# A transformer layer with FP4-rounded feed-forward weights: normalised gate and up values written to their final place, another assignment of the rounding, and new instruction orders

### Which function is being tuned?

```python
x = x + autocorrelation(layernorm(x), ctx)   # FFT correlation of 16 heads, top-4 lags, softmax, rolled V, Wo
x = x + attn(layernorm(x))                   # q and k normalised by row, q * sum(k * v), W_out
x = x + ffn(layernorm(x))

def fp4_quant_dequant(x):                    # blocks of 16 along the last dimension
    scale = max(max|block| / 6, 1e-12)
    return nearest_of(0, .5, 1, 1.5, 2, 3, 4, 6)(|x| / scale) * sign(x) * scale
def fp4_linear(x, w):                        # w_gate, w_up: 1408 x 512; w_down: 512 x 1408
    return fp4_quant_dequant(x) @ fp4_quant_dequant(w).T
ffn(x) = fp4_linear(silu(fp4_linear(x, w_gate)) * fp4_linear(x, w_up), w_down)
```

### What was edited?

Normalised gate and up values are written by N straight to `wgu`, and every later step of those pieces reads and writes `wgu` in place. A slot of `raw` therefore waits only for N before it is loaded again. W of a gate or up piece now writes runs of 64 contiguous values. The kinds of the pieces change (kinds P and Q, VectorE's W, from 10 pieces to 8; K stays at 4; D from 1 to 2; O and U from 2 to 3), all four order strings and the order of the loads change, both groups of idle matmuls (`fill104`, `fill212`) are gone, and `sums`, `wsh_raw` and a copy of the four indicator columns live in PSUM instead of SBUF. Piece 14, whose matmuls M14 stood ahead of `gu0`, is now rounded on GpSimd.

```diff
-KINDS = "PQQQOQQQKPKQOKQDK"
+KINDS = "PQDQOKOQKQQQPUKDK"
...
-    piece0 piece1 first rows piece2 late piece3 piece4 piece5 piece6 wk piece7 piece8 wq piece9 wv piece10 piece11
-    wo piece12 piece13 wkk wqq wvv piece14 wout piece15 piece16
+    piece0 piece1 first piece2 rows piece3 late piece4 wk piece5 piece6 wq piece7 wv piece8 piece9 piece10 piece11
+    wo piece12 wqq wkk piece13 piece14 wvv wout piece15 piece16
...
-    prime ctx@1 pair0@0 M0 M1 fill104@1 biask@2 biasq@1 M2 k xdft@2 ks@0 M3 q M4 biasv@2 corr@1 M5 v wT@0 ab@1 M6
-    ot0@0 ot1 y0@2 y1 pair1@1 M7 xT@1 M9 y2 sdT@0 kk@1 qq@0 M11 norm@1 vv@2 qT@0 kvT@2 t0@0 z@1 M12 pair2@2 t1@0
-    fill212@2 t2@2 t3@1 xq0@0 xq1@2 M14 gu0 gu1 t4@0 t5@5 hT0@7 t6@6 t7@0 t8@7 dn0@5 dn1 dn2 hT1@4 t9@6 t10@0 dn3
-    dn4 dn5
+    prime ctx@1 biask@1 pair0@0 M0 k M1 biasv@2 ks@0 xdft@1 M3 biasq@0 q M4 corr@1 v M6 wT@2 ab@0 y0@2 ot0@1 M7 ot1
+    y1 pair1@0 M9 y2 xT@1 M10 sdT@0 kk@1 qq@2 M11 norm@1 vv@2 qT@1 kvT@2 t0@1 z@0 M12 pair2@2 M13 t1@1 t2@2 t3@1
+    xq0@2 xq1@1 gu0 gu1 t4@0 t5@5 hT0@0 t6@4 t7@7 t8@6 dn0@0 dn1 t9@5 hT1@6 dn2 t10@7 dn3 dn4 dn5
...
-    L0@1 A0 B0 A1 L1@0 sd0 ctx eye warmexp A2 L2@1 L3@0 A3 A4 xn k B4 xdft ks A5 L4@1 A6 L5@0 O4 lags exp L6@1 A7 wT
-    v warmsqrt A8 B8 ot A9 L7@0 B9 L9@1 xT sd1 x0 A10 sdT A11 B10 kk sq0 L11@0 qq sq1 root qT A12 L12@1 B12 t0 O12
-    sd2 t1 a0@1 x1 A13 t2 t3 A14 L14@0 xq0 B13 xq1 A15@0 warmsilu g0 A16 B16 a1@2 g1 t4 hT0 t5 t6 t7 a2@2 hT1 t8 t9
+    A0 ctx L0@0 B0 eye sd0 A1 A2@1 xn A3 L1@0 A4 k L3@1 B4 xdft ks A5 B5 L4@0 warmsqrt A6 L6@1 lags B6 O4 v exp A7
+    wT L7@0 A8 O6 B8 ot A9 L9@0 L10@1 A10 sd1 xT sdT x0 A11 kk L11@1 sq0 qq sq1 root A12 B12 qT L12@0 L13@1 A13 A14
+    t0 B14 sd2 t1 x1 a0@0 t2 t3 xq0 O13 xq1 warmsilu A15@0 g0 A16 B16 a1@2 g1 t4 t5 hT0 t6 a2@2 t7 t8 hT1 t9 warmexp
...
-    R0 C0 V0 R1 C1 V1 statsa0 statsa1 R2 C2 V2 lna0 lna1 R3 C3 R4 C4 V3 lna2 lna3 V4 W0 W1 lna4 lna5 R5 R6 lna6 C5
-    V5 W2 R7 C6 V6 R8 W3 C7 V7 prod0 prod1 spec0 C8 spec1 R9 topk0 topk1 C9 V8 topk2 topk3 topk4 topk5 V9 W5 o0 o1
-    R10 C10 V10 W6 R11 statsb0 statsb1 lnb6 lnb0 lnb1 C11 lnb2 V11 lnb3 lnb4 lnb5 lnb7 R12 C12 W7 W9 R13 V12 norm1
-    norm C13 norm2 norm3 V13 norm4 W11 norm5 kv aT R14 R15 z C14 statsc0 C15 statsc1 R16 lnc6 lnc0 lnc1 r0 V14 c0 v0
-    n0 lnc3 lnc2 C16 lnc4 lnc5 lnc7 s0 d0 m0 V15 V16 W14 S15 T15 u0 r1 c1 v1 n1 s1 d1 m1 u1 r2 c2 v2 n2 s2 d2 m2 out
+    R0 C0 V0 R1 statsa0 statsa1 C1 V1 R2 C2 V2 R3 C3 lna0 lna1 V3 R4 lna2 lna3 C4 lna4 lna5 S2 lna6 V4 W0 T2 R5 C5
+    V5 R6 C6 V6 W1 W3 R7 prod0 prod1 ind spec0 C7 spec1 V7 topk0 R8 topk1 topk2 C8 R9 V8 topk3 topk4 C9 topk5 V9 R10
+    o0 R11 o1 C10 V10 C11 V11 W7 R12 statsb0 statsb1 lnb6 lnb0 lnb1 lnb2 lnb3 lnb4 lnb5 lnb7 C12 W9 V12 R13 W10 R14
+    W11 norm1 norm norm2 norm3 norm4 C13 norm5 V13 C14 kv aT V14 R15 R16 z statsc0 statsc1 W12 lnc6 lnc0 lnc1 r0 c0
+    v0 n0 lnc3 lnc2 C15 lnc4 lnc5 lnc7 s0 d0 m0 V15 S15 T15 C16 V16 u0 r1 c1 v1 n1 s1 d1 m1 u1 r2 c2 v2 n2 s2 d2 m2
+    out
...
-    N0 N1 B1 N2 N3 B2 N4 B3 N5 N6 B5 B6 N7 N8 N9 B7 N10 S8 T8 N11 W4 B11 S10 W8 N12 T10 W10 N13 W12 N14 N15 B14 S13
-    N16 T13 S16 W13 W15 T16 W16
+    N0 N1 N2 N3 B1 N4 B3 N5 N6 W2 S5 N7 T5 N8 B7 N9 N10 B9 S8 B10 N11 T8 B11 N12 N13 N14 B13 S14 W4 W5 N15 W6 W8 T14
+    N16 W13 W14 W15 S16 T16 W16
...
-        sums = sb("sums", [P, 2, HH])
...
-        wsh_raw = sb("wsh_raw", [HEADS, SEQ])
...
+        wsh_raw = early_home[0:HEADS, 144:208]
+        sums = early_home[:, 208:224].rearrange("p (a h) -> p a h", h=HH)
+        ind, nind = early_home[:, 240:242], early_home[:, 242:244]
...
-        def scaled(u):
+        def gate_up(u):
+            return wgu[:, :, u * PCOLS:(u + 1) * PCOLS]
+
+        def values(u):
+            return gate_up(u) if u < NGU else blocks(piece(u))
+
+        def like(u, ap):
+            return ap.rearrange("p (a b) -> p a b", b=PCOLS if u < NGU else QB)
+
+        def each(u, per_block):
...
-                return wgu[:, :, u * PCOLS:(u + 1) * PCOLS].rearrange("p e c -> p c e")
-            return blocks(piece(u))
+                return per_block[:, u, :].unsqueeze(1).broadcast_to([P, QB, PCOLS])
+            nb = piece_width(u) // QB
+            return per_block[:, u, 0:nb].unsqueeze(2).broadcast_to([P, nb, QB])
...
-                        name, value = written(i - NRAW)
-                        sp.wait_ge(s[name], value)
+                        sp.wait_ge(s["pool_norm"], i - NRAW + 1)
...
-            def per_block(values, u):
-                nb = piece_width(u) // QB
-                return values[:, 0:nb].unsqueeze(2).broadcast_to([P, nb, QB])
-
...
-                    pool.tensor_tensor(blocks(piece(i)), blocks(piece(i)), per_block(rcp[:, i, :], i),
+                    nb = piece_width(i) // QB
+                    dst = gate_up(i).rearrange("p e c -> p c e") if i < NGU else values(i)
+                    pool.tensor_tensor(dst, blocks(piece(i)), rcp[:, i, 0:nb].unsqueeze(2).broadcast_to([P, nb, QB]),
...
-                    pool.tensor_tensor(piece(i), piece(i), shape(i),
+                    pool.tensor_tensor(values(i), values(i), like(i, shape(i)),
...
-                    pool.tensor_tensor(piece(i), shape(i), piece(i),
+                    pool.tensor_tensor(values(i), like(i, shape(i)), values(i),
...
-                    pool.tensor_tensor(scaled(i), blocks(piece(i)), per_block(scl[:, i, :], i),
+                    pool.tensor_tensor(values(i), values(i), each(i, scl),
...
-                    act.activation(shape(i), piece(i), ACT.Square, scale=BEND).then_inc(s["act_bend_p"], 1)
+                    act.activation(like(i, shape(i)), values(i), ACT.Square, scale=BEND).then_inc(s["act_bend_p"], 1)
...
-                    act.activation(piece(i), laid(i), ACT.Copy).then_inc(s["act_out"], 1)
+                    act.activation(values(i), like(i, laid(i)), ACT.Copy).then_inc(s["act_out"], 1)
...
-                    act.activation(laid(i), piece(i), ACT.Copy, scale=-1.0).then_inc(s["act_lay"], 1)
+                    act.activation(like(i, laid(i)), values(i), ACT.Copy, scale=-1.0).then_inc(s["act_lay"], 1)
...
-                    data = piece(i) if st == "A" else tokens_part(i)
+                    data = values(i) if st == "A" else tokens_part(i)
+                    bend = bent(st, i, piece_width(i) if st == "A" else data.shape[1])
...
-                    act.activation(bent(st, i, data.shape[1]), data, ACT.Square, scale=BEND)\
+                    act.activation(like(i, bend) if st == "A" else bend, data, ACT.Square, scale=BEND)\
...
-                    step["S", i] = shift(data, bent("A", i, w))
+                    step["S", i] = shift(values(i), like(i, bent("A", i, w)))
...
-                    unshift(data, bent("A", i, w)).then_inc(s["dve_round"], 1)
+                    unshift(values(i), like(i, bent("A", i, w))).then_inc(s["dve_round"], 1)
...
-                    dve.tensor_tensor(scaled(i), blocks(laid(i)), spread(sc, nb, QB),
+                    dve.tensor_tensor(values(i), like(i, laid(i)), each(i, scl),
...
+                elif st == "ind":
+                    dve.wait_ge(ld["late"], 16)
+                    step["ind", 0] = mark(dve.tensor_copy(early_home[:, 240:244], late_sb[:, C_IND:C_IND + 2 * NH]))
...
-                        dve.wait_ge(ld["late"], 16)
-                        dve.tensor_scalar(sdind[:, :], late_sb[:, C_NIND:C_NIND + NH], rs[:, 0:1], negw[:, 0:1],
+                        seen(step["ind", 0])
+                        dve.tensor_scalar(sdind[:, :], nind, rs[:, 0:1], negw[:, 0:1],
...
-                            sums[:, :, :], prod[:, :, :].rearrange("p a (h d) -> p a h d", d=DH), AX_X, ALU.add))
+                            sums, prod[:, :, :].rearrange("p a (h d) -> p a h d", d=DH), AX_X, ALU.add))
...
-                                          sums[:, :, :].unsqueeze(2).broadcast_to([P, 2, NH, HH]),
+                                          sums.unsqueeze(2).broadcast_to([P, 2, NH, HH]),
...
-                        dve.scalar_tensor_tensor(wsh_raw[:, :], lagged[:, TOPK:TOPK + SEQ], -BIG, ex, ALU.is_equal,
+                        dve.scalar_tensor_tensor(wsh_raw, lagged[:, TOPK:TOPK + SEQ], -BIG, ex, ALU.is_equal,
...
-                        dve.tensor_scalar(wsh[:, :], wsh_raw[:, :], exr[:, 0:1], None, ALU.mult)\
+                        dve.tensor_scalar(wsh[:, :], wsh_raw, exr[:, 0:1], None, ALU.mult)\
...
-                        dve.tensor_scalar(rkind[:, :], late_sb[:, C_IND:C_IND + NH], rk, rs[:, 0:1], ALU.mult,
+                        dve.tensor_scalar(rkind[:, :], ind, rk, rs[:, 0:1], ALU.mult,
```

### What did one profiled run look like?

How to read it: one execution, slowest core, us unless ns; L and a number is a source line. 1 busy time by engine, 2 the same in 40 slices (tenths; PEclk the granted TensorE clock), 3 DMA queues, 4 the chain that set the end, 5 groups by cost and what they waited for, 6 DMA issues and landing times.

```text
span 110.2 us, 2501 instructions; the slowest of 8 cores (103.5 to 110.2 us)
## 1 busy us (share of the span) xinstructions
PE 82.5 (75%) x1016; PEld 50.1 (45%) x1016; DVE 74.1 (67%) x140; ACT 60.6 (55%) x95; POOL 68.6 (62%) x48
## 2 busy tenths in 40 slices
PE   4205069399990998769499997988859997689990
PEld 1005026133540355443335355638744996568660
DVE  0366859999999898977998077689802547633501
ACT  5008992384994537993746307536991815138150
POOL 3055573969498277499999999009499803992000
PEclk9999999855997559999955799599995999999999
DMA  1999999999999999999844000000000000000001
GB/s 30 268 248 316 283 345 346 326 328 327 351 355 320 346 300 361 357 354 285 324 122 196 0 0 0 6 0 0 0 6 0 6 6 6 0 6 0 0 6 48
DMA packets 4046, 18.13 MB, mean 164 GB/s; under 512 B 450, under 2 KB 578, under 8 KB 3010
## 3 DMA queue, kind: packets, MB, share of 16 engines
q1 hardware_dynamic: 4036, 17.98, 49.5%
HBM read 17.85 MB, written 0.13 MB: 163 GB/s over the span
## 4 chain that ended last, share of the span: by engine, by line
PE 40%; DVE 32%; DMA 11%; issue 8%; SPq 3%; POOL 3%; ACT 1%; DVEq 0%
PE banks L851 12%; DMA raw<-in_w_gate_up 11%; PE banks L1020 10%; DVE wgu L623 8%; DVE banks L584 7%; PE banks L1055 5%; PE banks L884 4%; PE banks L1043 3%; DVE rcp L614 2%; PE banks L841 2%; POOL raw L422 2%; SPq L402 2%; DVE sdind L715 1%; SPq L404 1%; DVE pbd L733 1%
## 5 line engine op out<-in xcount | busy, mean ns | idle before, releaser
L422 POOL TENSOR_TENSOR raw<-raw,rcp 128x1024 f32<-128x1024 f32 (+1 forms) x17 | 32.0, 1881 | 17.3 <-DVE rcp L614 17.1
L584 DVE TENSOR_REDUCE banks<-raw 128x64 f32<-128x1024 f32 (+1 forms) x17 | 20.0, 1185 | 7.9 <-DMA raw<-in_w_gate_up 7.8
L547 ACT ACTIVATE banks<-raw 128x1024 f32<-128x1024 f32 x12 | 12.2, 1020 | 10.7 <-POOL raw L422 6.5
L532 ACT ACTIVATE vb<-raw 128x1024 bf16<-128x1024 f32 (+1 forms) x16 | 16.2, 1019 | 0.1
L623 DVE TENSOR_TENSOR wgu<-banks,scl 128x1024 f32<-128x1024 f32 x8 | 14.9, 1904 | 0.0
L884 PE MATMUL banks<-vb,plus 128*128 128x512 bf16 x24 | 9.5, 485 | 7.2 <-ACT minus L522 3.9
L1020 PE MATMUL banks<-wgu,wqq 32*64 32x192 f32 (+1 forms) x512 | 11.3, 323 | 1.7 <-issue 1.7
L1020 PEld LDWEIGHTS banks<-wgu,wqq 32*64 32x64 f32 x512 | 10.0, 137 | 3.6 <-issue 3.3
L429 POOL TENSOR_TENSOR raw<-raw,vb 128x1024 f32<-128x1024 f32 (+1 forms) x4 | 7.5, 1886 | 5.0 <-ACT vb L535 4.8
L442 POOL TENSOR_TENSOR raw<-raw,scl 128x1024 f32<-128x1024 f32 (+1 forms) x4 | 6.8, 1714 | 5.6 <-ACT raw L538 5.5
L426 POOL TENSOR_SCALAR vb<-vb 128x1024 bf16<-128x1024 bf16 x8 | 8.4, 1044 | 2.8 <-ACT vb L532 2.3
(11 more groups left out here) (150 smaller groups left out, 140.2 us busy)
## 6 DMA issues: line engine op xcount, KB each, us to landing
raw<-in_w_gate_up SPq DMA_DIRECT2D x11, 512.0 KB, 13.0
raw<-in_w_down SPq DMA_DIRECT2D x5, 512.0 KB, 16.3
w_first<-in_Wk SPq DMA_DIRECT2D x1, 1024.0 KB, 16.1
w_first<-in_Wq SPq DMA_DIRECT2D x1, 1024.0 KB, 20.5
w_first<-in_Wv SPq DMA_DIRECT2D x1, 1024.0 KB, 23.4
wo<-in_Wo SPq DMA_DIRECT2D x1, 1024.0 KB, 18.5
wkk<-in_Wkk SPq DMA_DIRECT2D x1, 1024.0 KB, 18.3
wqq<-in_Wqq SPq DMA_DIRECT2D x1, 1024.0 KB, 20.1
```

The lines of the kernel that those rows point to most:

```text
L422: pool.tensor_tensor(blocks(piece(i)), blocks(piece(i)), per_block(rcp[:, i, :], i), ALU.mult).then_inc(s["pool_norm"], 1)
L532: act.activation(shape(i), piece(i), ACT.Square, scale=BEND).then_inc(s["act_bend_p"], 1)
L547: act.activation(laid(i), piece(i), ACT.Copy, scale=-1.0).then_inc(s["act_lay"], 1)
L584: return mark(dve.tensor_reduce(dst, blocks(data), AX_X, ALU.max, apply_absolute_value=True))
```

### How fast was the old version?

| what | value |
|---|---|
| time, median of 2 executions | 113.46 us (112.75 to 114.17) |
| the profiled execution: its time / its span on the slowest core | 112.35 / 110.2 us |
| TensorE matmul busy | 82.5 us, 75% of the span |
| VectorE busy | 74.1 us, 67% |
| GpSimd busy | 68.6 us, 62% |
| ScalarE busy | 60.6 us, 55% |
| chain of waits, by engine | TensorE 40%, VectorE 32%, DMA 11% |
| HBM read | 17.85 MB |

### What did the forecast say?

VectorE bounds up to about 50 us, then the latency chain through both attention blocks, then the gate, up and down products. Gains of 8.4 us less about 2 us give 113.5 - 6.4, about 107.0 us, range 103.5 to 111.2.

### Faster or slower?

The kernel now needs 6.9% less time.

The changed kernel takes 105.22 us (median of 11 executions, 104.46 to 105.75) against 113.19 us for the kernel before (10 executions): ratio 0.9312, 95% interval 0.9264 to 0.936, about 8 us less. The profiled execution took 104.88 us, with spans from 101.0 to 103.1 us by core (before: 103.5 to 110.2). Executions in which one die was disturbed are left out of every ratio and interval, and where too few are left no interval is given.

A forecast was written before the change was run, and what follows sets the result against it.

The forecast's parts named there:

- Ahead of the correlation, 3.3 us expected: Ahead of the correlation: contiguous scalings at 1.22 instead of 1.90 us, a block maximum moved behind, earlier loads; 3.3 us gained.
- From the correlation to the second layernorm, 0.5 us more gained: Between correlation and second layernorm: TensorE's products are nearly as late as VectorE, so only 0.5 us more is gained.
- The small products sdind 1.3 us and rkind 0.4 us: Small VectorE products: reading the indicator from PSUM instead of SBUF saves 1.3 us in sdind and 0.4 us in rkind.
- TensorE's wait for piece 14 ahead of the gate product, 2.9 us: Ahead of the gate product: with piece 14 rounded on GpSimd the wait goes and the product starts 2.9 us sooner.
- 2 us against it: Set against the gains: about 2 us, as GpSimd has more work and M10, now ahead of sdT, may wait for it.
- its slow case: GpSimd behind: M10, M11 delay attention 5 us; gate product loses 5 us at low clock; about 116 us.

### Why was the prediction right, and which of its steps were not?

The prediction was 107.0 us and the time 105.22 us. The main cause of the 8 us is two small parts of the change that shorten VectorE's instructions on the chain: contiguous scaling of the gate and up pieces (1904 to 1195 ns each; undone alone, it cost 3.1 us) and small operands in PSUM instead of SBUF (undone alone, they cost 3.1 us). With both left out of the changed kernel it took 109.19 us, so together they are worth 4.7 us in it, and the rest of the change brought 3.1 us. Put into the old kernel by themselves, with its orders and idle matmuls, the new layout and the PSUM operands took it from 112.6 to 102.6 us, more than the whole change brought. Part of what they bring comes by TensorE's clock: four products (v of the first attention block; kk, qq and wout, which are k, q and the output of the second) took 13.5 us together on the slowest core before and 7.8 us with the two parts alone. The traces show shorter waits for VectorE ahead of them; that these keep the clock up was not run by itself.

- **Ahead of the correlation, 3.3 us expected, from shorter scalings, a block maximum moved behind it and earlier loads.** Right: the product of the correlation starts 3.7 us sooner on the slowest core, and with the scaling by block put back it started 2.8 us later again. The product with wk began 4.3 us sooner (19.30 instead of 23.63 us), although it still waited 2.39 us for its weights. Missed was pbd, the small VectorE product ahead of the correlation matmuls, which also lost an SBUF operand and went from 1.26 to 0.19 us, another 1.1 us.
- **From the correlation to the second layernorm, 0.5 us more gained.** Wrong, and the largest miss: this stretch went from 12.5 to 14.8 us. The claim was that TensorE's products bound it. What bound it was the new order: the exponential starts 3.6 us behind the lags, behind three other ScalarE instructions and a table load of 1.28 us (before: 1.0 us behind), TensorE then idles 2.16 us, and its next matmuls run at the lower clock, four rounding matmuls among them between the two halves of one product. With the old orders and the two good parts the stretch took 10.2 us, and TensorE had its full clock. Two gains that the prediction missed lie in this stretch as well: the softmax weights' product wsh, whose operand moved to PSUM too, went from 1.44 to 0.26 us, and the v product from 3.60 to 1.95 us. The new order cost more than both.
- **The small products sdind 1.3 us and rkind 0.4 us, by reading PSUM.** Right: sdind went from 1.57 to 0.28 us, the stretch from the statistics of the second layernorm to sdind's transpose from 5.54 to 4.38 us, and rkind from 0.66 to 0.27 us.
- **TensorE's wait for piece 14 ahead of the gate product, 2.9 us.** Right that it goes, wrong in size: from the start of the token transposes to that of the gate product it went from 5.53 to 4.41 us, 1.1 us. The transposes themselves took 3.64 instead of 2.33 us, at the lower clock.
- **2 us against it for GpSimd's work and the rounding matmuls of piece 10, put ahead of sdind's transpose.** The named cause did not show at that size: these matmuls waited 0.4 us for GpSimd. The idle matmuls, which the prediction put only into its slow case, cost about that much: ten of them put back made the kernel 1.7 us faster, since without them the transposes and the first part of the gate product ran at the lower clock (the gate and up product took 15.0 instead of 13.0 us on the slowest core).
- **Not foreseen at all:** the kk, qq and wout products on the slowest core took 2.73, 3.68 and 3.47 us before and 1.95 us each after, 4.0 us of clock. On the other seven cores before, these three lost 1.0 to 1.6 us together, and the slowest core sets the time. At the last addition the median core gained 5.0 us (104.53 to 99.52) and the slowest 7.2 us. TensorE's timeline of the kernel before, with the v product first:

```profile
38.10 3.60 PE L851 MATMUL banks<-w_first,ch 128*64 128x256 f32 x16
...
54.11 2.73 PE L851 MATMUL banks<-wkk,xT 128*64 128x256 f32 x16
...
57.92 3.68 PE L851 MATMUL banks<-wqq,xT 128*64 128x256 f32 x16
...
68.53 3.47 PE L851 MATMUL banks<-wout,aT 128*64 128x256 f32 x16 [0.18 <-DVE aT L800]
```

So the parts that the prediction named as gains are real, but that the total came near is in part luck: gains that were missed (pbd, and the clock of the slowest core in the second block) made up for a stretch that was forecast the wrong way and a term that was too large.

### What carries over to other kernels?

Lay an intermediate out so that the last and most frequent pass over it is contiguous, even if one earlier writer has to scatter: here GpSimd's scattered write cost 1978 instead of 1932 ns, and VectorE's pass fell from 1904 to 1195 ns. (Look at every engine that makes the pass: GpSimd's own scaling took longer in the new layout, 2360 instead of 1984 ns.) Look for very small VectorE instructions that take over a microsecond: if they end exactly when a GpSimd instruction ends, give them a PSUM operand. Change the data's place and the order of the work in separate steps, and keep idle matmuls until the trace shows that the clock holds without them; tested together, the good parts here hid a rest that, added to them, cost about 2 us, and ten idle matmuls put back earned 1.7 us.

### What did the runs show of the hardware that was not expected?

- A VectorE instruction on 128 x 2 elements took 1.38 to 1.57 us while GpSimd was busy and the operand in SBUF, and 0.28 us from PSUM with GpSimd equally busy; one on 16 x 64 elements took 1.44 us before and 0.23 us, with the same SBUF operands, when it happened to meet GpSimd idle.
- GpSimd's scaling of a gate or up piece became slower although it is contiguous: 2360 ns in place in `wgu`, with the scale repeated over the outer dimension, against 1984 ns from `raw` to `wgu` with scattered writes and the scale repeated over the inner one. Which of the three differences costs the time was not run. VectorE went the other way. GpSimd's groups of the changed kernel:

```profile
L430 POOL TENSOR_TENSOR wgu<-raw,rcp 128x1024 f32<-128x1024 f32 x11 | 21.6, 1978 | 10.5 <-DVE rcp L623 10.5
L450 POOL TENSOR_TENSOR wgu<-wgu,scl 128x1024 f32<-128x1024 f32 x5 | 11.7, 2360 | 0.0
```

GpSimd's groups of the kernel before:

```profile
L422 POOL TENSOR_TENSOR raw<-raw,rcp 128x1024 f32<-128x1024 f32 x16 | 30.9, 1932 | 17.3 <-DVE rcp L614 17.1
...
L442 POOL TENSOR_TENSOR wgu<-raw,scl 128x1024 f32<-128x1024 f32 x3 | 6.0, 1984 | 0.1
```

- Cores that run one program at one time differed by up to 6.7 us in span before (103.5 to 110.2) and by 2.1 us after, with TensorE's clock as the visible difference: a product of 16 matmuls took 1.95 us on one core and 3.68 us on another.
